# The residual row of a two-layer GNN kernel: one VectorE and two GpSimd passes become two fused VectorE passes

## What was changed

The subtraction of the mean and the product with gamma become one scalar_tensor_tensor on VectorE. The product with 1/sd and the sum with x + beta become another, which writes x1, on VectorE too. x + beta stays on GpSimd. The first pass no longer needs 1/sd, so it waits for the variance only. The new pass stands behind the first one in VectorE's step, one unit further down the pipeline.

```diff
 GpSimd
-                    if u := at.ahead(X1):
-                        pool.wait_ge(z_ready, u.r + 1)
-                        nc.gpsimd.tensor_tensor(y_s[:, u.c, :], y_s[:, u.c, :], gamma_g[:, :],
-                                                ALU.mult).then_inc(zg_ready, 1)
                     if u := at.ahead(MLP):
                         pool.wait_ge(h_ready, u.r + 1)
                         pool.wait_ge(var_x, u.r + 1)
                         nc.gpsimd.tensor_tensor(x_s[:, u.c, :], x_s[:, u.c, :], beta_g[:, :],
                                                 ALU.add).then_inc(xb_ready, 1)
-                    if u := at.ahead(X1):
-                        if not u.stays and due(u.n):
-                            pool.wait_ge(x1_out[u.d], u.n * 16)
-                            pool.wait_ge(h1_ready, u.r - 7)
-                        pool.wait_ge(xb_ready, u.r + 1)
-                        pool.wait_ge(zg_ready, u.r + 1)
-                        pool.nop(nofuse=True)
-                        nc.gpsimd.tensor_tensor(x1_of(u), y_s[:, u.c, :], x_s[:, u.c, :],
-                                                ALU.add).then_inc(x1_ready, 1)
 VectorE
                     if u := at.ahead(Z):
-                        dve.wait_ge(inv_y, u.r + 1)
+                        dve.wait_ge(var_y, u.r + 1)
                         for k in range(G):
                             cols = slice(k * D, (k + 1) * D)
-                            ins = nc.vector.tensor_scalar(y_s[:, u.c, cols], y_s[:, u.c, cols],
-                                                          mv_y[:, u.c, k, 0:1], rs_y[:, u.c, k:k + 1],
-                                                          ALU.subtract, ALU.mult)
+                            ins = nc.vector.scalar_tensor_tensor(
+                                out=y_s[:, u.c, cols], in0=y_s[:, u.c, cols],
+                                scalar=mv_y[:, u.c, k, 0:1], in1=gamma_g[:, cols],
+                                op0=ALU.subtract, op1=ALU.mult)
                         ins.then_inc(z_ready, 1)
+                    if u := at.ahead(X1):
+                        if not u.stays and due(u.n):
+                            dve.wait_ge(x1_out[u.d], u.n * 16)
+                            dve.wait_ge(h1_ready, u.r - 7)
+                        dve.wait_ge(inv_y, u.r + 1)
+                        dve.wait_ge(xb_ready, u.r + 1)
+                        dve.wait_ge(z_ready, u.r + 1)
+                        dve.nop(nofuse=True)
+                        for k in range(G):
+                            cols = slice(k * D, (k + 1) * D)
+                            ins = nc.vector.scalar_tensor_tensor(
+                                out=x1_of(u)[:, cols], in0=y_s[:, u.c, cols],
+                                scalar=rs_y[:, u.c, k:k + 1], in1=x_s[:, u.c, cols],
+                                op0=ALU.mult, op1=ALU.add)
+                        ins.then_inc(x1_ready, 1)
```

More of the change, by code:

```diff
@@ L804, in build @@
                      "ht_ready", "hid_ready", "act_ready", "proj_ready", "y_ready", "bn_y",
-                     "var_y", "root_y", "inv_y", "z_ready", "zg_ready", "xb_ready", "x1_ready", "bn_1", "var_1",
+                     "var_y", "root_y", "inv_y", "z_ready", "xb_ready", "x1_ready", "bn_1", "var_1",
                      "root_1", "terms_1", "h1_ready", "tr1_ready", "h1t_ready", "m_proj", "m_ready",
@@ L809, in build @@
              ht_ready, hid_ready, act_ready, proj_ready, y_ready, bn_y,
-             var_y, root_y, inv_y, z_ready, zg_ready, xb_ready, x1_ready, bn_1, var_1,
+             var_y, root_y, inv_y, z_ready, xb_ready, x1_ready, bn_1, var_1,
              root_1, terms_1, h1_ready, tr1_ready, h1t_ready, m_proj, m_ready,
```

## What the kernel has to compute

```python
h = relu(layernorm(x))                               # x: 50000 x 128, float32
# layer 0, over edges (src, dst): hidden = relu(h[src] @ W1 + b1); res = child[dst] - (hidden @ W2 + b2)
y = h + (segment_mean(res, src) @ Wu + bu)
x1 = x + (y - mean(y)) * rsqrt(var(y) + 1e-5) * gamma + beta
h1 = relu(layernorm(x1))
# layer 1: messages [h1[src], edge_attr], each divided by its norm, mean over dst,
out = x1 + l2norm(segment_mean(msg, dst) @ W.T + b)
```

## The kernel as it stood

| what | value |
|---|---|
| time, median of 3 | 2852.17 us (2850.11 to 2853.98) |
| span of the profiled execution | 2841.7 us |
| TensorE busy | 1703.7 us (60%) |
| VectorE busy | 1809.0 us (64%) |
| GpSimd busy | 1924.6 us (68%) |
| ScalarE busy | 936.9 us (33%) |
| in 900 to 1000 us: TensorE, VectorE, ScalarE, GpSimd busy | 98.48, 86.13, 82.12, 64.72 us |
| in 1200 to 1300 us: the same | 100.00, 90.04, 83.04, 66.78 us |
| granted clock of TensorE in both | 0.97 |
| VectorE's pass that the change replaces (L932), one unit | 1.10 to 1.48 us |
| each of GpSimd's passes over a unit (L879, L884, L893) | 1.27 us |

### Its profile

How to read it: one execution, slowest core, us unless ns; L and a number is a source line. 1 busy time by engine, 2 the same in 40 slices (tenths; PEclk the granted TensorE clock), 3 DMA queues, 4 the chain that set the end, 5 groups by cost and what they waited for, 6 DMA issues and landing times. The chain is left out here.

```text
span 2841.7 us, 47840 instructions
## 1 busy us (share of the span) xinstructions
PE 1703.7 (60%) x9933; PEld 1305.3 (46%) x9933; DVE 1809.0 (64%) x8774; ACT 936.9 (33%) x3100; POOL 1924.6 (68%) x1584
## 2 busy tenths in 40 slices
PE   5534344359999999998656565555556565653000
PEld 2223233226777777777545444444444454542000
DVE  5645555449988888896645455454545454453999
ACT  1000000017888888887111111111111111110887
POOL 0188888846666666665788888888888888885222
PEclk8656656669999999999666776766666666665555
DMA  7743434333555554554444444444444444433998
GB/s 269 273 75 68 73 68 70 72 77 117 162 165 167 166 159 164 165 176 157 101 72 72 71 72 71 75 69 75 69 73 72 71 72 71 72 64 49 300 300 280
DMA packets 238898, 342.04 MB, mean 120 GB/s; under 512 B 34806, under 2 KB 115452, under 8 KB 236988
## 3 DMA queue, kind: packets, MB, share of 16 engines
q1 hardware_dynamic: 139644, 239.04, 27.3%
q0 software_dynamic: 96832, 75.64, 19.1%
q10 hardware_dynamic: 2304, 26.22, 2.2%
HBM read 184.24 MB, written 156.51 MB: 120 GB/s over the span
## 5 line engine op out<-in xcount | busy, mean ns | idle before, releaser
L365 POOL DMA_INDIRECT sum<-l_combined,l_put x536 | 862.0, 1608 | 171.0 <-issue 158.9
L293 PE MATMUL ps_cnt<-l_onehot_t,l_onehot_p 128*128 128x392 f16 x392 | 178.2, 502 | 503.2 <-DVE l_onehot_t L248 500.6
L354 POOL DMA_INDIRECT l_taken<-node_msg,l_take x392 | 383.2, 978 | 129.3 <-issue 117.3
L346 ACT COPY l_combined<-ps_sum 128x512 f32<-128x512 f32 x134 | 78.5, 586 | 1117.1 <-DMA sum<-l_combined,l_put 742.1
L335 PE MATMUL ps_sum<-l_msg,l_marks 128*128 128x128 f32 x1960 | 377.7, 377 | 8.1 <-issue 4.3
L335 PEld LDWEIGHTS ps_sum<-l_msg,l_marks 128*128 128x128 f32 x1960 | 374.0, 293 | 17.9 <-issue 12.7
L293 PEld LDWEIGHTS ps_cnt<-l_onehot_t,l_onehot_p 128*128 128x128 f16 x392 | 40.6, 104 | 609.8 <-DVE l_onehot_t L248 609.6
L335 PE MATMUL ps_sum<-l_taken,l_marks 128*128 128x128 bf16 x1080 | 119.1, 308 | 275.7 <-DMA l_taken<-child_proj,l_take 275.7
L354 POOL DMA_INDIRECT l_taken<-child_proj,l_take x148 | 155.3, 1050 | 162.5 <-DVE l_take L691 117.7
L335 PEld LDWEIGHTS ps_sum<-l_taken,l_marks 128*128 128x128 bf16 x1080 | 110.8, 145 | 292.4 <-issue 245.4
L316 DVE CUSTOM_DVE_ANT_0 l_junk<-l_marks,before 128x256 bf16<-128x256 f32 (+7 forms) x540 | 233.9, 489 | 4.7
(11 more groups left out here) (181 smaller groups left out, 4328.3 us busy)
## 6 DMA issues: line engine op xcount, KB each, us to landing
node_msg<-up_msg_s SPq DMA_DIRECT2D x98, 258.0 KB, 2.6
sum<-zeros_big ACTq DMA_DIRECT2D x14, 1792.0 KB, 8.8
up_x_s<-in_x SPq DMA_DIRECT2D x98, 256.0 KB, 2.9
up_s_s<-sum SPq DMA_DIRECT2D x98, 256.0 KB, 2.9
sum<-zeros SPq DMA_DIRECT2D x98, 256.0 KB, 3.1
l_keys<-in_dst_rows SPq DMA_DIRECT2D x98, 256.0 KB, 3.4
out_s_s<-sum SPq DMA_DIRECT2D x98, 256.0 KB, 4.0
out<-out_res_s SPq DMA_DIRECT2D x98, 256.0 KB, 3.8
```

The source lines that it names most:

```text
L293: nc.tensor.matmul(cnt_bank[:, 0:TILES], onehot_p[:, u.c2 * G + t, :], onehot_t[:, u.c2 * G + t, :], start=False, stop=False, skip_group_c ...
L354: nc.gpsimd.indirect_dma_start(rows[:, u.c, k, :], None, source[:, :], bass.IndirectOffsetOnAxis(ap=take[:, u.c, k:k + 1], axis=0)).then_i ...
L365: nc.gpsimd.indirect_dma_start(target[:, :], bass.IndirectOffsetOnAxis(ap=put[:, u.c, k:k + 1], axis=0), combined[:, u.c2, k * D:(k + 1) * ...
```

## Expected

TensorE was taken to set the middle stage's pace, with VectorE close behind. VectorE's net +0.75 us a unit over 0.62 of slack gave 0.13 x 98 = 13 us, so likeliest 2864 us, range 2848 to 2892.

## Timing with the edit

Slower: a run takes 4.2% more time than it did.

| | before | after |
|---|---|---|
| time, median | 2851.14 us | 2969.9 us (2966.52 to 2973.29) |
| ratio, 95% interval | | 1.0421 (1.0406 to 1.0436) |
| span of the profiled execution | 2841.7 us | 2968.2 us |
| VectorE busy | 1809.0 us | 1961.6 us |
| GpSimd busy | 1924.6 us | 1688.1 us |

The account below looks back on a forecast made before the run.

Parts of the forecast that it names:

- What bounds the stage: Middle stage: TensorE, 98 to 100% busy, sets the pace; VectorE, 86 to 90% busy, has 0.62 us a unit of slack.
- The added pass: VectorE, middle stage: the extra pass that writes x1 costs 1.0 to 1.3 us a unit after overlap with its neighbour.
- The pass with gamma: VectorE, middle stage: the fused first pass takes 1.10 us for four tiles against 1.35, saving 0.25 us a unit.
- Less GpSimd traffic gives time back: Middle stage: GpSimd losing two passes of 1.27 us may give VectorE back another 0.1 to 0.4 us a unit.
- The net and its effect: VectorE, middle stage: about +0.75 us a unit over 0.62 of slack, 0.13 x 98 = 13 us slower.
- The other side: Middle stage: VectorE's unit gets shorter, TensorE's stalls shrink about 0.8 us a turn, 2843 us; faster by over 0.2%: chance 0.14.

## Afterwards

### Why the prediction was wrong

- **What bounds the stage.** Said: TensorE sets the pace, VectorE is close behind with 0.62 us a unit to spare. TensorE was 98 to 100% busy before, and with the change it came to wait for VectorE, 35.9 us in 500 instead of 4.9. This held, but the 0.62 us did not carry what was put on them (see the net, below).
- **The added pass.** Priced at 1.0 to 1.3 us a unit from the last stage's passes. It measured 1.13 us, with a start-to-start cost of 1.05. This held.
- **The pass with gamma: the step that failed.** It was priced at 1.10 us for four tiles, a saving of 0.25 us over today's pass of 1.35, from a pass of the same form in the last stage. It measured 2.24 us a unit. The form was priced rightly: with GpSimd idle it takes 1.12 us. But the old pass was no dearer, 1.10 us with GpSimd idle and 1.38 in the mean where GpSimd's pass that squares h1 ran into it; that square pass stays, so the form had no 0.25 us to give. And what was missed is that GpSimd's x + beta would now run under the first pass. The prediction let GpSimd go with the words that losing two passes frees no path there. Before, x + beta stood behind GpSimd's product with gamma, which waited for VectorE's pass over y; with the product gone, it began 1.8 us earlier against the start of VectorE's pass (0.85 us after it instead of 2.66 us). With one wait on GpSimd that puts x + beta behind x1, and no work taken away, the pass fell to 1.12 us a unit and the kernel from 2969.9 to 2883.25 us. **That collision is the main cause: 87 of 119 us.** With x + beta left in its place but cut to 4 of 512 columns, the pass took 1.33 us a unit and the kernel 2882.01 us, the same.
- **Less GpSimd traffic gives time back.** Said: 0.1 to 0.4 us a unit, from the spread of today's pass, 1.10 to 1.48 us. That spread came from the square pass, which stays, and not from the two passes taken away. These had run beside VectorE's statistics, 0.27 us a tile before and after, and beside its pass with an input in PSUM, 1.12 us, and had held neither. 0.38 us a unit did come back, in a 4-element tensor_tensor of VectorE (506 ns before, 126 ns after). But the two passes taken away had not held it either. In the kernel before it ended within 0.03 us of the end of x + beta in each of the 69 units of 800 to 1300 us, and x + beta only moved: the first pass now lost 2.24 - 1.12 = 1.12 us, three times that. So the size was right by luck and the sum had the wrong sign. How long GpSimd is busy says little; what VectorE runs at that time says it.
- **The net and its effect: the second step that failed.** Forecast: +0.75 us a unit over 0.62 of slack, 13 us (the middle of its own bounds is 1.15 - 0.25 - 0.25 = 0.65). With x + beta held back, VectorE's unit behind the loop's end grew by 6.87 - 6.03 = 0.84 us, near the forecast, and yet the kernel was 33 us slower than before. VectorE's waits for TensorE, averaged over a turn, were not a store to draw on at the loop's end, where VectorE stops: it came there 0.39 us ahead of TensorE instead of 1.03. TensorE waited behind it 2.24 us instead of 0.59, once a turn, and the granted clock over a turn was 0.94 instead of 0.97, part of the time at its lower level of 1.2 GHz. A turn of eight units took 61.4 us instead of 58.2. This term, said to be 13 us, was 33. That the longer wait and the lower clock go together is read from the traces; no run took them apart.
- **The other side.** The prediction's strongest way to a faster kernel was that GpSimd's two passes had slowed VectorE more widely than counted. GpSimd did slow VectorE, but with the passes that stay, and the change made that worse.

The Trainium skill, SBUF — State Buffer, "Who interferes with whom", says that VectorE and GpSimd share a pair of SBUF ports as an exclusive lock: a VectorE instruction with two SBUF inputs, or one such as tensor_scalar in a two-port mode, and a GpSimd instruction that reads SBUF exclude each other, the later one blocks fully, and the order of issue decides which that is. The traces agree. Where VectorE was second, single instructions of the first pass took up to 1379 ns against a median of 341, about as long as GpSimd's pass beside them; where GpSimd was second, its own pass took 2.01 us instead of 1.27. The pass with its second input in PSUM (1.12 us) and the statistics with one SBUF input (0.27 us a tile) were not held. With a tensor_scalar over one SBUF tensor in place of the fused first pass, the pass was held too, 2.15 us a unit, and the kernel took 2960.36 us; which mode it ran in no trace shows.

### What to carry to other kernels

A wait that is removed together with an instruction may have held back another instruction of the same engine; before an instruction is taken off GpSimd, look where those behind it will move, and what VectorE runs there. In this kernel GpSimd's passes cost nothing beside VectorE's statistics or its pass with an input in PSUM, and a wait that puts them there can be worth more than the work that was saved: here one wait brought back 87 us. The hold may sit in a tiny instruction, so look for means that are too long for the size. Slack that is averaged over a loop's turn was not available at the loop's end, where one engine stops: what counted there was how far it was ahead of the limiting engine when it stopped.

### What the runs showed of the hardware

- A VectorE scalar_tensor_tensor over 4 elements took 1.23 us instead of 0.15 us, a tensor_tensor over 4 elements 0.51 instead of 0.13 and a tensor_scalar over 4 elements 0.57 instead of 0.14, each as it came while a GpSimd pass was under way, and each ended with that pass.
- The fp32 tensor_scalar over one 128x128 tile takes as long as the scalar_tensor_tensor over two, 1.10 against 1.12 us for four, with GpSimd idle, and is held by GpSimd in the same way (597 and 618 ns an instruction in the mean).
- GpSimd's pass is held in turn: 2.01 us instead of 1.27 when it began 0.25 us after VectorE's second pass had begun.
- In the kernel before, TensorE's one wait for another engine in a turn was 0.59 us; its granted clock was 0.86 over 12 us from there (1032 to 1044) and 1.00 over the next 12. With x + beta held back the wait was 2.24 us and the clock 0.86 over both stretches of 12 us (1056 to 1068, 1068 to 1080).
